# Retention block on one core: the prefix tile of the values written by VectorE through a mask

**Trace summary.** The page is one execution under the profiler, slowest core; times in us unless marked ns, Lnnn a source line. Parts: engine busy times, 40 slices in busy tenths (PEclk is TensorE's granted clock), DMA queues, the critical chain, the costliest instruction groups (busy, mean ns, idle before and its releaser), DMA issues.

```text
span 105.0 us, 4019 instructions
## 1 busy us (share of the span) xinstructions
PE 86.9 (83%) x1582; PEld 70.2 (67%) x1582; DVE 64.6 (62%) x226; ACT 56.6 (54%) x154; POOL 60.2 (57%) x98
## 2 busy tenths in 40 slices
PE   6937872979999999999999999894989997464780
PEld 6924331948787887887879859693869995233450
DVE  5564743236865975866655744444355999997760
ACT  4020375057456485495573943900333879998940
POOL 7742599502582864974998336000077899878700
PEclk9995899589999999999999999999999999985555
DMA  1899435768165566566655647452000000111133
GB/s 50 210 262 325 89 89 101 55 157 51 11 162 43 45 163 44 86 120 43 147 63 36 172 29 111 100 33 17 6 0 9 0 0 0 50 50 53 50 100 100
DMA packets 43666, 8.48 MB, mean 81 GB/s; under 512 B 34688, under 2 KB 43392, under 8 KB 43648
## 3 DMA queue, kind: packets, MB, share of 16 engines
q1 hardware_dynamic: 43648, 8.23, 44.0%
HBM read 3.51 MB, written 2.10 MB: 53 GB/s over the span
## 4 chain that ended last, share of the span: by engine, by line
PE 47%; issue 17%; DVE 13%; DMA 6%; SPq 5%; POOL 5%; ACT 2%; DVEq 0%; POOLq 0%
PE pQ L868 12%; PE pA L927 11%; PE pR L902 4%; DMA Wg<-wgate 4%; PE pR L916 4%; PE pY L951 3%; PE pY L938 3%; DVE st L738 2%; DVE ZC L753 2%; DMA VB<-VD 2%; SPq L277 2%; PE pH L874 2%; POOL H L429 2%; PE pK L890 1%; PE pK L892 1%
## 5 line engine op out<-in xcount | busy, mean ns | idle before, releaser
L351 POOL TENSOR_TENSOR QK<-T 128x256 f32<-128x256 f32 x16 | 11.6, 728 | 20.8 <-DVE T L624 11.2
L927 PEld LDWEIGHTS pA<-QG,KX 128*128 128x128 f32 x128 | 17.0, 200 | 1.6
L927 PE MATMUL pA<-QG,KX 128*128 128x128 f32 x128 | 17.6, 284 | 0.0
L868 PE MATMUL pQ<-Wqkv,HT 128*128 128x384 f32 x32 | 14.8, 558 | 2.7 <-DMA Wg<-wgate 1.9
L487 ACT COPY QG<-pK 32x256 f32<-32x256 f32 x32 | 11.6, 363 | 9.4 <-PE pK L892 8.8
L622 DVE TENSOR_TENSOR T<-pQ,K 128x256 f32<-128x256 f32 x16 | 6.8, 424 | 14.5 <-PE pQ L868 12.9
L640 DVE TENSOR_TENSOR AM<-pA,K 128x512 f32<-128x512 f32 x16 | 11.1, 692 | 5.6 <-PE pA L927 5.1
L473 ACT ACTIVATE KX<-pK,K 128x256 f32<-128x256 f32 x32 | 12.6, 476 | 0.2
L496 ACT COPY VD<-pQ 128x128 f32<-128x128 f32 x16 | 4.3, 276 | 13.0 <-DVE T L624 13.0
L337 POOL TENSOR_SCALAR XN<-X,mv,rs 128x128 f32<-128x128 f32 x12 | 9.5, 800 | 0.5
L916 PE MATMUL pR<-VB,QK 128*32 128x128 f32 x128 | 6.8, 283 | 3.2 <-DMA VB<-VD 3.2
(11 more groups left out here) (126 smaller groups left out, 198.3 us busy)
## 6 DMA issues: line engine op xcount, KB each, us to landing
X<-x SPq DMA_DIRECT2D x8, 128.0 KB, 4.3
values<-VD SPq DMA_DIRECT2D x8, 128.0 KB
VB<-VD SPq DMA_DIRECT2D x8, 128.0 KB
VX<-values SPq DMA_DIRECT2D x32, 32.0 KB, 2.9
out<-OUT SPq DMA_DIRECT2D x7, 128.0 KB, 1.8
VB<-VD SPq DMA_DIRECT2D x8, 96.0 KB
VB<-VD SPq DMA_DIRECT2D x8, 64.0 KB
K<-consts SPq DMA_DIRECT2D x1, 418.0 KB, 4.7
```

Of the source, the lines that this page charges most:

```text
L351: pool.tensor_tensor(QK[:, g % 2, i, :], T1[:, n % 2, :], T2[:, n % 2, :], ALU.add).then_inc(qk_ready, 1)
L868: pe.matmul(pQ[n % 2][:, 0:3 * C], tokens, Wqkv[:], start=True, stop=True).then_inc(qkv_psum, 1)
L927: ins = pe.matmul(pA[n % 2][:, P * m:P * m + P], KX[:, b, NJ * i + m, :, :].rearrange("p j s -> p (j s)"), QG[:, b, :, t], start=True, sto ...
```

**Old kernel.**

| what | number |
| --- | --- |
| time, median of 3 runs | 105.82 us (105.28 to 105.98) |
| time of the profiled execution | 106.77 us |
| its span | 105.0 us |
| TensorE (PE) busy | 86.9 us, 83% |
| VectorE (DVE) busy | 64.6 us, 62% |
| ScalarE (ACT) busy | 56.6 us, 54% |
| GpSimd (POOL) busy | 60.2 us, 57% |
| in the chain that ended last: PE, issue, DVE, DMA | 47%, 17%, 13%, 6% |
| scores masked by VectorE, 128x512 from PSUM | x16, 692 ns each |
| values copied by ScalarE, 128x128 from PSUM | x16, 276 ns each |
| TensorE waiting for VB's transfers | 3.2 us |

**Reference program.**

```python
h = _layernorm(x) * (1 + ca) + sa
q, k, v = jnp.split(h @ w_qkv.T, 3, axis=-1)          # 16 heads of 8
q, k = _rope_xpos(q, k, T)
scores = jnp.einsum('bhtd,bhsd->bhts', q, k) * HEAD_DIM ** (-0.5)
scores = scores * mask[None]                          # gamma ** (t - s), causal
y = jnp.einsum('bhts,bhsd->bhtd', scores, v)
...                                                   # group norm of y to yn
x = x + ga * ((silu(h @ w_gated.T) * yn) @ w_proj.T)
x = x + gb * quantized_ffn(_layernorm(x) * (1 + cb) + sb)
```

**Change tried.** VD, the four transfers a group, VB's memset and ScalarE's copies go. VectorE writes all of VB's copies of a tile in one product, PSUM values times a 0/1 mask, each operand repeated by a stride of zero, behind that tile's two rotation products. The store to HBM reads the last copy of VB, in which nothing is masked out. TensorE's waits on the values' copy and on the transfers become waits on that product. The constants grow by four columns.

```diff
--- before.py
+++ after.py
@@ -41,7 +41,7 @@
 ROUND = 12582912.0
 
 
-WIDTHS = dict(ident=P, ropec=2 * C, ropes=2 * C, carry=P, mask=L, kmask=L, jmask=NJ, heads=P)
+WIDTHS = dict(ident=P, ropec=2 * C, ropes=2 * C, carry=P, mask=L, kmask=L, jmask=NJ, until=NJ, heads=P)
 AT, _n = {}, 0
 for _k, _w in WIDTHS.items():
     AT[_k] = (_n, _n + _w)
@@ -83,6 +83,7 @@
         "mask": np.arange(L)[None, :] >= (p % L)[:, None],
         "kmask": (head_of % NJ)[:, None] == (np.arange(L) // D)[None, :],
         "jmask": (head_of % NJ)[:, None] == np.arange(NJ)[None, :],
+        "until": (p // L)[:, None] <= np.arange(NJ)[None, :],
         "heads": (head_of[:, None] == head_of[None, :]) / -float(D),
     }
     return np.concatenate([np.asarray(c[k], np.float32) for k in WIDTHS], axis=1)
@@ -139,7 +140,6 @@
         T1 = sb("T1", [P, 2, 2 * C])
         T2 = sb("T2", [P, 2, 2 * C])
         QK = sb("QK", [P, 2, GT, 2 * C])
-        VD = sb("VD", [P, 2, GT, C])
         QG = sb("QG", [C, 2, NG, GW])
         KX = sb("KX", [C, 2, NC, NJ, L])
         VX = sb("VX", [P, 2, NJ, GT * NG, NJ, D])
@@ -202,7 +202,7 @@
         mod_rows_loaded = sem("mod_rows_loaded")
         weights_loaded = sem("weights_loaded")
         out_weights_loaded = sem("out_weights_loaded")
-        qg_zeroed, vb_zeroed, vx_zeroed = sem("qg_zeroed"), sem("vb_zeroed"), sem("vx_zeroed")
+        qg_zeroed, vx_zeroed = sem("qg_zeroed"), sem("vx_zeroed")
         silu_ready, silu_rows = sem("silu_ready"), sem("silu_rows")
         mod_psum, mcol_ready, mrow_ready = sem("mod_psum"), sem("mcol_ready"), sem("mrow_ready")
         mod_step = sem("mod_step")
@@ -212,13 +212,12 @@
         xn_ready, ht_psum, ht_ready = sem("xn_ready"), sem("ht_psum"), sem("ht_ready")
         qkv_psum = sem("qkv_psum")
         g_psum, g_ready = sem("g_psum"), sem("g_ready")
-        rope_parts, qk_ready, vd_ready = sem("rope_parts"), sem("qk_ready"), sem("vd_ready")
+        rope_parts, qk_ready, vb_ready = sem("rope_parts"), sem("qk_ready"), sem("vb_ready")
         kt_psum, kx_ready = sem("kt_psum"), sem("kx_ready")
         qg_ready = sem("qg_ready")
         v_stored = [sem("v_stored0"), sem("v_stored1")]
         vx_loaded = [sem("vx_loaded0"), sem("vx_loaded1")]
         warm_zeroed = sem("warm_zeroed")
-        vb_loaded = [sem("vb_loaded0"), sem("vb_loaded1")]
         states_zeroed = sem("states_zeroed")
         kv_psum, states_ready = sem("kv_psum"), sem("states_ready")
         a_psum, a_ready, y_partial = sem("a_psum"), sem("a_ready"), sem("y_partial")
@@ -266,23 +265,11 @@
             sp.dma_start(Frow[:, 0, :], wscale.partition_broadcast(P)).then_inc(out_weights_loaded, 16)
             sp.dma_start(Frow[:, 1, :], fbias.partition_broadcast(P)).then_inc(out_weights_loaded, 16)
 
-            def prefix_v(g):
+            def store_v(g):
 
                 b = g % 2
-                sp.wait_ge(vd_ready, GT * (g + 1))
-                if g >= 2:
-                    sp.wait_ge(kv_psum, GT * (g - 1))
-                for m in range(NJ):
-                    rows = slice(L * m, L * m + L)
-                    sp.dma_start(VB[rows, b, m:NJ].rearrange("p k i c -> p k (i c)"),
-                                 VD[rows, b].rearrange("p i c -> p (i c)")[:, None, :].to_broadcast([L, NJ - m, GW]))\
-                        .then_inc(vb_loaded[b], 16)
-
-            def store_v(g):
-
-                b = g % 2
-                sp.wait_ge(vd_ready, GT * (g + 1))
-                sp.dma_start(values[g].rearrange("s (m x) -> m s x", m=NJ), VD[:, b].rearrange("p i c -> p (i c)"))\
+                sp.wait_ge(vb_ready, GT * (g + 1))
+                sp.dma_start(values[g].rearrange("s (m x) -> m s x", m=NJ), VB[:, b, NJ - 1].rearrange("p i c -> p (i c)"))\
                     .then_inc(v_stored[b], 16)
 
             def load_v(g):
@@ -298,10 +285,8 @@
                     sp.dma_start(VX[L * j:L * j + L, b, :, :, j, :].rearrange("p m n e -> p (m n) e"), parts[j])\
                         .then_inc(vx_loaded[b], 16)
 
-            sp.wait_ge(vb_zeroed, 1)
             for g in range(GROUPS):
                 store_v(g)
-                prefix_v(g)
                 load_v(g)
             for g in range(GROUPS - 1):
                 sp.wait_ge(out_ready, GT * (g + 1))
@@ -486,27 +471,14 @@
                     rows = slice(L * q, L * q + L)
                     act.copy(QG[rows, b, q, :], pK[rows, 0:GW]).then_inc(qg_ready, 1)
 
-            def keep_v(g, i):
-
-                b, n = g % 2, GT * g + i
-                act.wait_ge(rope_parts, 2 * (n + 1))
-                if i == 0 and g >= 2:
-                    act.wait_ge(vb_loaded[b], 16 * NJ * (g // 2))
-                    act.wait_ge(v_stored[b], 16 * (g // 2))
-                act.copy(VD[:, b, i, :], pQ[n % 2][:, 2 * C:3 * C]).then_inc(vd_ready, 1)
-
             def keep_y(g):
                 act.wait_ge(y_psum, g + 1)
                 act.copy(Y[:, GW * g:GW * g + GW], pY[:, 0:GW]).then_inc(y_ready, 1)
 
             norm_in(0)
-            keep_v(0, 0)
-            keep_v(0, 1)
             norm_in(1)
             spread_q(0)
             spread_k(0)
-            keep_v(1, 0)
-            keep_v(1, 1)
             for g in range(GROUPS):
                 if g >= 1:
                     keep_y(g - 1)
@@ -515,9 +487,6 @@
                 if g + 1 < GROUPS:
                     spread_q(g + 1)
                     spread_k(g + 1)
-                if g + 2 < GROUPS:
-                    keep_v(g + 2, 0)
-                    keep_v(g + 2, 1)
                 if g + 3 < GROUPS:
                     norm_in(g + 3)
                 if g < EARLY:
@@ -624,6 +593,15 @@
                 dve.tensor_tensor(by_half(T2[:, n % 2, :]), by_half(ps[:, 0:2 * C])[:, :, ::-1, :],
                                   by_half(const["ropes"]), ALU.mult).then_inc(rope_parts, 1)
 
+            def prefix_v(g, i):
+
+                b, n = g % 2, GT * g + i
+                if i == 0 and g >= 2:
+                    dve.wait_ge(kv_psum, GT * (g - 1))
+                    dve.wait_ge(v_stored[b], 16 * (g // 2))
+                dve.tensor_tensor(VB[:, b, :, i, :], pQ[n % 2][:, None, 2 * C:3 * C].to_broadcast([P, NJ, C]),
+                                  const["until"][:, :, None].to_broadcast([P, NJ, C]), ALU.mult).then_inc(vb_ready, 1)
+
             def states(n):
 
                 dve.wait_ge(kv_psum, n + 1)
@@ -666,7 +644,6 @@
                     dve.tensor_copy(wf0[:], W8[:]).then_inc(gate_ready, 1)
 
             dve.memset(warm[:], 0.0).then_inc(warm_zeroed, 1)
-            dve.memset(VB[:], 0.0).then_inc(vb_zeroed, 1)
             dve.memset(SC[:, 3, :, :], 0.0).then_inc(states_zeroed, 1)
             ln1(0)
             ln1_apply(0)
@@ -681,9 +658,11 @@
             ln1_apply(1)
             for i in range(GT):
                 rope(0, i)
+                prefix_v(0, i)
             ln1(2)
             for i in range(GT):
                 rope(1, i)
+                prefix_v(1, i)
             ln1(3)
             for g in range(GROUPS):
                 states(GT * g)
@@ -693,10 +672,12 @@
                     dve.tensor_copy(mrow[:], pY[:].rearrange("p (a c) -> p a c", a=4)).then_inc(mrow_ready, 1)
                 if g + 2 < GROUPS:
                     rope(g + 2, 0)
+                    prefix_v(g + 2, 0)
                 mask_scores(GT * g + 1)
                 states(GT * g + 1)
                 if g + 2 < GROUPS:
                     rope(g + 2, 1)
+                    prefix_v(g + 2, 1)
                 if g >= 1:
                     group_stats(g - 1)
                 if g + 4 < GROUPS:
@@ -863,7 +844,7 @@
                 pe.wait_ge(weights_loaded, 32)
                 pe.wait_ge(ht_ready, g + 1)
                 if n >= 2:
-                    pe.wait_ge(vd_ready, n - 1)
+                    pe.wait_ge(vb_ready, n - 1)
                 tokens = HT[:, g, P * i:P * i + P]
                 pe.matmul(pQ[n % 2][:, 0:3 * C], tokens, Wqkv[:], start=True, stop=True).then_inc(qkv_psum, 1)
 
@@ -876,7 +857,7 @@
             def late_gate(g):
 
                 k, half = (g - EARLY) // 2, (g - EARLY) % 2
-                pe.wait_ge(vd_ready, TILES)
+                pe.wait_ge(vb_ready, TILES)
                 pe.matmul(pQ[k][:, GW * half:GW * half + GW], Wg[:], HT[:, g, :], start=True, stop=True)\
                     .then_inc(g_psum, 1)
 
@@ -908,7 +889,7 @@
             def add_prefixes(g, i, first):
 
                 b, n = g % 2, GT * g + i
-                pe.wait_ge(vb_loaded[b], 16 * NJ * (g // 2 + 1))
+                pe.wait_ge(vb_ready, n + 1)
                 if first and n >= 1:
                     pe.wait_ge(states_ready, n)
                 for q in range(NG):
```

**Predicted.** TensorE, without a gap in the loop, was taken to bound the time there, with waits at the start and last groups. Gains of 1.6 + 0.4 + 1.5 = 3.5 us gave 105.8 to 102.3 us, range 100.7 to 104.3 (8 in 10).

**Effect.** Faster: a run takes 2.9% less time than it did.

The kernel with the change took 102.53 us (median of 4 runs, 101.94 to 103.32), the kernel before 105.9 us beside it: a ratio of 0.9705, 95% interval 0.9613 to 0.9797. Measured again beside the later experiments it took 102.66 us against 105.18 us, ratio 0.9757 (0.9703 to 0.981). The profiled execution took 103.32 us with a span of 101.2 us; that of the kernel before took 106.77 us with a span of 105.0 us. They lie 0.8 and 0.9 us above their medians. The spans stand 3.8 us apart, the times of the two executions 3.45 us and the medians 2.5 to 3.4 us: about 0.3 us of what the span gained is lost outside it (time less span is 1.8 us before and 2.1 us after). All ratios leave out executions in a disturbed state, of which the profiled one of the kernel before is one and which the medians still hold, so ratios, medians and traces need not agree to the last digit.

A forecast was written before the change was run, and what follows sets the result against it.

The forecast's parts named there:

- term for the clock: First scores at the start: shorter idle time may keep the clock up, up to 1 us, of which 0.4 us counted.
- term for the end: Last groups: of TensorE's 1.8 us of waits about 1.5 us go, the store itself coming some 0.4 us later.
- The first scores sooner by 1.6 us: Start: prefixes run before ScalarE has spread the keys; that spreading, ending at 17.1 us, then releases the scores; gain 1.6 us.
- the product between the rotations would delay it by 0.2 us: Start: the product between the two rotations holds ScalarE's spreading of the keys back some 0.2 us, to 17.1 us.
- Nothing in the loop: Loop: 1.4 us more on VectorE in a group of about 7 us fits into its idle time; gain 0.
- The rival: Loop: product delays second score mask, TensorE stalls about 0.5 us in each of eight groups; 106.3 us, no separate chance.

**Why the prediction was right, and where its terms were off.**

The main cause: the first group's masked tile no longer comes by four transfers. In the kernel before, TensorE stood idle for 2.75 us until they landed, and ran the next stretch at a granted clock of 0.65 to 0.67. With the change the first scores begin 1.48 us sooner, and the faster work behind them makes the second scores 2.88 us sooner, of 3.8 us between the two traces. With the transfers left in the first group alone, the kernel gained only 0.4% (0.9% at most). A second part of the change keeps this gain: with the transfers left in groups 1 to 5 the kernel gained 1.3%, with none left 2.4% measured beside it.

The forecast of 102.3 us, 3.5 us less, met 102.53 us, and the path was the forecast one; that it came so near is partly luck. Its term for the clock was too small by 1 us, its term for the end was too large by 0.5 us in the two traces, and about 0.3 us that the span gained was lost outside it. By the two ratios the gain was 3.1 and 2.6 us.

- **The first scores sooner by 1.6 us.** It was 1.48 us (18.73 to 17.25 us), or 1.66 us counted from the first projection, whose weights landed 0.18 us later in the second trace. That ScalarE's spreading of the keys would take over as the last wait came as said. That the product between the rotations would delay it by 0.2 us did not: it ended 8.36 us after the first projection began, and 8.35 us with the change, as VectorE had been idle for 0.52 us ahead of the second rotation. That it ended at 17.10 us instead of 16.93 us, as forecast, comes from the weights alone and is luck.
- **The clock, counted as 0.4 us of up to 1.** This term was mis-sized: it gave 1.40 us in the traces, where the forecast's most was 1 us. The forecast counted the first eight score matmuls (1.92 to 1.13 us), but the lower clock had reached over the transposes and the next projection too, to 22.5 us. With 11 matmuls of zeros put into the wait of the kernel before, and nothing else changed, the kernel took 104.71 instead of 105.47 us, ratio 0.988 (0.982 to 0.994), some 1.3 us.
- **Nothing in the loop.** Right for the full change: 32.80 us before and 32.88 us after for the same stretch, with VectorE at 6.28 of 8 us. The rival, that the product would hold up the score masks by 0.5 us a group, is refuted by that.
- **1.5 us at the last groups.** In the two traces it gave 0.98 us. Other traces put it higher: from the first scores of group 6 to the last values' matmuls the kernels with the transfers in groups 1 to 7 took 16.56 us (before), 16.75 (the product for the first group alone) and 16.87 (matmuls put into the wait), and those without them 15.58 and 15.41 (the changed kernel, run twice), 15.19 (ScalarE's copies put back) and 15.07 us (the transfers in the first group alone). So the term is worth 1.0 to 1.8 us, and the forecast lies inside. (With the transfers left in groups 1 to 5 alone it took 16.61 us, as the last values came late.) Its reason was in part wrong. The forecast took the values read back to be held up by the four issues ahead of their loads. Behind those issues stood the store's own landing: the first load follows the store's issue by 3.36 us even with nothing between them, 4.13 us before. So 1.02 us of the wait for the values stayed in that trace, where it had been 1.34; the wait of 0.47 us for the masked tile is gone.
- **What the forecast did not see.** It took SyncE's queue to matter at the last groups only. The queue was nearly full all along, nine issues in 6.0 to 6.9 us of a group's 7. With the product for the first group alone, TensorE reached the second scores as early as with the full change, and the kernel took 104.14 instead of 105.47 us (ratio 0.9867, interval 0.973 to 1.0004); a store of a tile copied at 31.29 us was issued at 32.01. With the product for groups 0, 6 and 7 it took 104.73 instead of 105.18 us (0.987, 0.9802 to 0.9938), and TensorE waited 0.56 us for transfers in the loop and 2.32 us for the values at the end.
- **What had no part.** With ScalarE's 16 copies put back the changed kernel took 101.93 us beside 102.66 us. VB's memset ended at 3.12 us in the kernel before, long before the first projection got its weights at 8.57 us.

Open is the exact split: the first group alone gives between 0 and 2.7% by its interval, and the spans of the two traces are 3.8 us apart where the times differ by 2.6 to 3.1 us, of which only the 0.3 us outside the span are accounted for. That the full queue takes the gain back rests on two traces, and was not tried by itself. How much the traffic of the transfers, apart from their places in the queue, slowed the loads was not tried either.

**What to carry to other kernels.**

A transfer that TensorE waits for at the start can cost more than its latency: here it came back from 2.75 us of idle time at half clock, worth another 1.3 us. An elementwise product with a 0/1 mask, on an engine with idle time that already reads the data, can replace copies and transfers: here two products of 0.69 us stand for two copies and four transfers in each group. And when an early stage is made faster, look at the queue that ran beside it with little slack: here about half of the gain was missing while the transfers of the middle groups stayed.

**What the hardware showed that was not expected.**

The clock of the first projections differed between executions: the two tiles' first projections took 2.93 us in the traces of the kernels before and after, behind 1.94 and 2.40 us of idle time, but 1.56 us in the kernel with the copies back, behind 1.52 us. None of the edits touches what runs there. The timeline of that kernel:

```profile
8.23 1.56 PE L864 MATMUL pQ<-Wqkv,HT 128*128 128x384 f32 x4 [1.52 <-DMA Wg<-wgate]
```

Not all of these 1.37 us arrive: the second scores began 11.02 us after the first projection there, and after 11.76 us in the changed kernel, since the second tile's rotation now had to wait for the first product (begun at 9.93 us, the rotation at 10.53 us). So some 0.7 us of the scatter between executions can be made there. The length of the idle time alone does not tell which it will be, as the kernel with the product for groups 0, 6 and 7 took 2.93 us behind only 1.74 us. And a wait of 1.19 us for ScalarE at 16 us left the clock at 1.00, where 2.75 us for the transfers had cost it.
